# A projection's copy moved ahead of the row scaling, and two-partition rounded bias products, in a graph layer with a mixture of experts

## The diff under test

ScalarE copies the projection of tile i-1 in step i, behind the zeroing and ahead of the scaling of row i-2; before, it copied that of tile i-2 in step i, behind the sign. The biases, of b_line, b_nb and the gate, are loaded onto two partitions; on the first stands the bias rounded to fp32r, on the second what the rounding left, and the bias products take two rows of ones and these two rows in fp32r instead of one row in fp32. ScalarE and VectorE make the pair once, ahead of the token loop, and ScalarE waits for all weights there.

```diff
@@ -118,7 +118,8 @@
         before = sb("before", [P, P], bf16)
         ones_bf = sb("ones_bf", [P, P], bf16)
         ones8 = sb("ones8", [P, NBR], bf16)
-        ones_row = sb("ones_row", [1, P])
+        ones_two = sb("ones_two", [2, P])
+        ones_pair = sb("ones_pair", [2, P], f32r)
         zeros = sb("zeros", [P, CQ * ROW])
         slot_numbers = sb("slot_numbers", [NT + 1, C], f16)
         slot_pq = sb("slot_pq", [P, CQ])
@@ -127,8 +128,13 @@
         w_line_sb = sb("w_line_sb", [P, DC, D])
         w_nb_sb = sb("w_nb_sb", [P, DC, D])
         gate_sb = sb("gate_sb", [P, DC, E])
-        gate_b_sb = sb("gate_b_sb", [1, E])
-        bias_sb = sb("bias_sb", [1, 2 * D])
+        bias_sb = sb("bias_sb", [2, 2 * D + E])
+        bias_high = sb("bias_high", [2, 2 * D + E], f32r)
+        bias_low = sb("bias_low", [2, 2 * D + E], f32r)
+        bias_first = sb("bias_first", [2, 2 * D + E])
+        bias_pair = sb("bias_pair", [2, 2 * D + E], f32r)
+        first = sb("first", [2, 1])
+        second = sb("second", [2, 1])
         ws1_sb = sb("ws1_sb", [P, DC, I])
         ws3_sb = sb("ws3_sb", [P, DC, I])
         ws2_sb = sb("ws2_sb", [P, IC, D])
@@ -248,6 +254,7 @@
         c_pool = sem("c_pool")
         c_dve = sem("c_dve")
         weights_in = sem("weights_in")
+        bias_paired = sem("bias_paired")
         spare_out = sem("spare_out")
         ln_x_in = [sem(f"ln_x_in{s}") for s in range(LN_IN)]
         ln_stats_link = sem("ln_stats_link")
@@ -346,7 +353,7 @@
         ROUTE = 3
         STEPS = NT + LAG
         N_W = 11
-        N_POOLC = 12
+        N_POOLC = 14
         CHUNKS = NT // NQ
         x_ln = x.rearrange("(p q) d -> p q d", p=P)
         xn_ln = xn_d.rearrange("(p q) d -> p q d", p=P)
@@ -386,10 +393,10 @@
             for dst, src in ((w_line_sb, w_line_t), (w_nb_sb, w_nb_t), (gate_sb, gate_t),
                              (ws1_sb, ws1), (ws3_sb, ws3), (ws2_sb, ws2)):
                 sp.dma_start(dst[:, :, :], src.rearrange("(k p) n -> p k n", p=P)).then_inc(weights_in, 16)
-            sp.dma_start(gate_b_sb[:, :], gate_b.rearrange("(a n) -> a n", a=1)).then_inc(weights_in, 16)
-            for part, src in enumerate((b_line, b_nb)):
-                sp.dma_start(bias_sb[:, part * D:(part + 1) * D], src.rearrange("(a n) -> a n", a=1))\
-                  .then_inc(weights_in, 16)
+            for r in range(2):
+                for part, src in enumerate((b_line, b_nb, gate_b)):
+                    sp.dma_start(bias_sb[r:r + 1, part * D:min((part + 1) * D, 2 * D + E)],
+                                 src.rearrange("(a n) -> a n", a=1)).then_inc(weights_in, 16)
 
             sp.dma_start(rows_d[T:T + C, :].rearrange("(p q) n -> p (q n)", p=P), zeros[:, :])\
               .then_inc(spare_out, 16)
@@ -479,7 +486,7 @@
             pool.memset(ident[:, :], 0.0).then_inc(c_pool, 1)
             pool.memset(before[:, :], 1.0).then_inc(c_pool, 1)
             pool.memset(ones_bf[:, :], 1.0).then_inc(c_pool, 1)
-            pool.memset(ones_row[:, :], 1.0).then_inc(c_pool, 1)
+            pool.memset(ones_two[:, :], 1.0).then_inc(c_pool, 1)
             pool.memset(zeros[:, :], 0.0).then_inc(c_pool, 1)
             pool.wait_ge(c_pool, 5)
             pool.affine_select(out=ident[:, :], in_=ident[:, :], compare_op=ALU.not_equal, fill=1.0,
@@ -488,6 +495,10 @@
             pool.affine_select(out=before[:, :], in_=before[:, :], compare_op=ALU.is_gt, fill=0.0,
                                base=0, pattern=[[1, P]], channel_multiplier=-1).then_inc(c_pool, 1)
             pool.iota(slot_numbers[:, :], pattern=[[1, C]], base=0, channel_multiplier=0,
+                      allow_small_or_imprecise_dtypes=True).then_inc(c_pool, 1)
+            pool.iota(first[:, :], pattern=[[0, 1]], base=1, channel_multiplier=-1,
+                      allow_small_or_imprecise_dtypes=True).then_inc(c_pool, 1)
+            pool.iota(second[:, :], pattern=[[0, 1]], base=0, channel_multiplier=1,
                       allow_small_or_imprecise_dtypes=True).then_inc(c_pool, 1)
             pool.iota(slot_pq[:, :], pattern=[[P, CQ]], base=0, channel_multiplier=1,
                       allow_small_or_imprecise_dtypes=True).then_inc(c_pool, 1)
@@ -605,6 +616,9 @@
                                           scale=ln_rstd[:, c % 2, q:q + 1], bias=ln_shift[:, c % 2, q:q + 1])
                 last.then_inc(ln_written, 1)
             act.wait_ge(c_pool, N_POOLC)
+            act.wait_ge(weights_in, 16 * 12)
+            act.activation(bias_high[:, :], bias_sb[:, :], ACT.Copy).then_inc(bias_paired, 1)
+            act.activation(ones_pair[:, :], ones_two[:, :], ACT.Copy).then_inc(bias_paired, 1)
 
             def zero_near(i):
                 if i.at_least(2):
@@ -623,12 +637,6 @@
             def step(i, valid):
                 if valid(-1):
                     sign(i.back(-1))
-                if valid(2):
-                    t = i.back(2)
-                    act.wait_ge(proj_done, t.n + 1)
-                    if t.at_least(1):
-                        act.wait_ge(z_read, t.n)
-                    act.activation(z_sb[:, :], ps_z[:, :], ACT.Copy).then_inc(z_copied, 1)
                 if valid(3):
                     t = i.back(3)
                     act.wait_ge(max_link, 2 * (t.n + 1))
@@ -657,6 +665,12 @@
                        .then_inc(diag_done, 1)
                 if valid(-1):
                     zero_near(i.back(-1))
+                if valid(1):
+                    t = i.back(1)
+                    act.wait_ge(proj_done, t.n + 1)
+                    if t.at_least(1):
+                        act.wait_ge(z_read, t.n)
+                    act.activation(z_sb[:, :], ps_z[:, :], ACT.Copy).then_inc(z_copied, 1)
                 if valid(2):
                     t = i.back(2)
                     act.wait_ge(shift_done, t.n + 1)
@@ -829,6 +843,14 @@
                 for _ in range(ROOT):
                     one()
             dve.wait_ge(c_pool, N_POOLC)
+            dve.wait_ge(bias_paired, 2)
+            dve.tensor_tensor(bias_low[:, :], bias_sb[:, :], bias_high[:, :].bitcast(fp32), ALU.subtract)\
+               .then_inc(bias_paired, 1)
+            dve.tensor_scalar(bias_first[:, :], bias_high[:, :].bitcast(fp32), first[:, :], None, ALU.mult)\
+               .then_inc(bias_paired, 1)
+            dve.wait_ge(bias_paired, 4)
+            dve.scalar_tensor_tensor(out=bias_pair[:, :], in0=bias_low[:, :].bitcast(fp32), scalar=second[:, :],
+                                     in1=bias_first[:, :], op0=ALU.mult, op1=ALU.add).then_inc(bias_paired, 1)
 
             rounds = dve.alloc_register("dve_more_rounds")
             dve.reg_mov(rounds, 0)
@@ -1147,7 +1169,8 @@
         @block.tensor
         def _(pe):
             pe.wait_ge(c_pool, N_POOLC)
-            pe.wait_ge(weights_in, 16 * 9)
+            pe.wait_ge(weights_in, 16 * 12)
+            pe.wait_ge(bias_paired, 5)
             pe.wait_ge(c_dve, 4)
 
             def count_full(i):
@@ -1196,7 +1219,7 @@
                     for h in range(DC):
                         pe.matmul(ps_scores, lhsT=xf_t[:, h, :], rhs=gate_sb[:, h, :],
                                   start=(h == 0), stop=False)
-                    pe.matmul(ps_scores, lhsT=ones_row[:, :], rhs=gate_b_sb[:, :], start=False, stop=True)\
+                    pe.matmul(ps_scores, lhsT=ones_pair[:, :], rhs=bias_pair[:, 2 * D:2 * D + E], start=False, stop=True)\
                       .then_inc(scores_done, 1)
                 if valid(-1):
                     count_full(i.back(-1))
@@ -1243,7 +1266,7 @@
                     pe.wait_ge(sums_copied, t.n + 1)
                     if t.at_least(1):
                         pe.wait_ge(z_read, t.n)
-                    pe.matmul(ps_z[:, :], lhsT=ones_row[:, :], rhs=bias_sb[:, :], start=True, stop=False)
+                    pe.matmul(ps_z[:, :], lhsT=ones_pair[:, :], rhs=bias_pair[:, 0:2 * D], start=True, stop=False)
                     for part, w in enumerate((w_line_sb, w_nb_sb)):
                         for h in range(DC):
                             last = pe.matmul(ps_z[:, part * D:(part + 1) * D], lhsT=sums_t[:, part * DC + h, :],
```

## The computation

```python
def _L0_gnn_ref(X, A, W_nb, b_nb, W_line, b_line, neibor_num):
    Ab = A > 0
    keep = Ab & (jnp.cumsum(Ab.astype(jnp.int32), axis=1) <= neibor_num)
    cnt = keep.sum(axis=1, keepdims=True).astype(X.dtype)
    nb_mean = (keep.astype(X.dtype) @ X) / jnp.maximum(cnt, 1.0)
    xj = jax.nn.leaky_relu(nb_mean @ W_nb.T + b_nb)
    xi = jax.nn.leaky_relu(X @ W_line.T + b_line)
    return xi + jnp.where(cnt > 0, xj, jnp.zeros((), X.dtype))
...
        scores = xf @ gate_w.T + adaptive_bias
        probs = jax.nn.softmax(scores, axis=-1)
        topw, topi = jax.lax.top_k(probs, K)
...
        shared = jax.nn.silu(xf @ ws1) * (xf @ ws3) @ ws2
        return (out + shared).reshape(B, S, D)
...
x = x + _L0_gnn_ref(_layernorm(x, axis=-1), adj, ..., 64)
x = x + _L0_ffn_ref(_layernorm(x, axis=-1)[None], ...)[0]
```

## The kernel as it stood

| what | value |
|---|---|
| median of three runs | 2532.93 us (2530.5 to 2534.11) |
| profiled execution, its own time | 2531.84 us |
| its span in the trace | 2529.5 us |
| TensorE busy, granted clock from 400 to 700 us | 240.26 of 300 us, 0.85 |
| VectorE busy in the same stretch | 253.61 of 300 us |
| ScalarE busy in the same stretch | 191.71 of 300 us |
| projection copy (ScalarE, L631) | 0.58 us each, 64 times |
| row scaling (ScalarE, L665) | 0.60 us each |
| sign (ScalarE, L619) | 7.11 us each; the first starts at 53.73 us |
| index search (VectorE, L852) | 8.69 us each |
| rounded product of 128x512 in the expert loop (L1281 to L1283) | 391 to 397 ns each |
| first TensorE instruction, behind the last bias load | 68.24 us |
| second adjacency block in SBUF, second sign starts | 81.15 us |

### One profiled run, no edit

How to read it: one execution, slowest core, us unless ns; L and a number is a source line. 1 busy time by engine, 2 the same in 40 slices (tenths; PEclk the granted TensorE clock), 3 DMA queues, 4 the chain that set the end, 5 groups by cost and what they waited for, 6 DMA issues and landing times.

```text
span 2529.5 us, 40353 instructions
## 1 busy us (share of the span) xinstructions
PE 2184.6 (86%) x11969; PEld 1733.3 (69%) x11969; DVE 1890.9 (75%) x4223; ACT 1504.6 (59%) x1987; POOL 1270.9 (50%) x1065
## 2 busy tenths in 40 slices
PE   0399939998399679899986999999999999999997
PEld 0266636665266356666665888888888888888886
DVE  6589969989699869899965766666666666666663
ACT  6577637776377467777733555555555555555553
POOL 0344444444445254454422656675656565656564
PEclk9888968888789778899887999999999999999998
DMA  8967737777367647677605666666666666666663
GB/s 348 403 240 297 288 131 282 286 295 285 135 266 297 235 165 312 260 306 302 267 29 172 154 157 155 157 155 159 151 158 152 158 152 158 154 157 154 158 151 36
DMA packets 211901, 523.24 MB, mean 207 GB/s; under 512 B 53154, under 2 KB 154977, under 8 KB 201430
## 3 DMA queue, kind: packets, MB, share of 16 engines
q1 hardware_dynamic: 134406, 428.08, 44.8%
q0 software_dynamic: 77184, 92.56, 19.6%
q10 hardware_dynamic: 80, 0.02, 0.0%
HBM read 510.74 MB, written 63.06 MB: 227 GB/s over the span
## 4 chain that ended last, share of the span: by engine, by line
PE 62%; ACT 12%; DVE 11%; issue 10%; DMA 3%; POOL 1%; DVEq 1%; POOLq 0%; SPq 0%; ACTq 0%
PE bank L1281 14%; PE bank L1283 14%; PE bank L1282 14%; ACT sign_sb L619 9%; PE bank L1209 4%; PE bank L1227 3%; PE bank L1316 2%; PE bank L1190 2%; PE bank L1249 1%; PE bank L1237 1%; PE bank L1197 1%; DVE lz_sb L929 1%; DVE idx_more L881 1%; DVE sign_sb L874 1%; PE bank L1173 1%
## 5 line engine op out<-in xcount | busy, mean ns | idle before, releaser
L507 POOL DMA_INDIRECT near<-xn_d,idx x512 | 517.4, 1010 | 652.0 <-DVE idx L852 418.6
L852 DVE FIND_INDEX8 idx<-ones,sign_sb 128x8 uint32<-128x8200 bf16 x64 | 556.3, 8693 | 0.3 <-issue 0.3
L619 ACT ACTIVATE sign_sb<-adj_sb,minus_half 128x8192 bf16<-128x8192 int32 x64 | 455.3, 7114 | 103.3 <-DVEq L901 82.5
L567 POOL DMA_INDIRECT gathered<-rows_d,slot_ids x256 | 282.5, 1103 | 413.2 <-DVE slot_ids L1077 324.1
L587 POOL DMA_INDIRECT out<-y_sb,add_ids x256 | 430.1, 1680 | 107.6 <-issue 86.1
L700 ACT ACTIVATE silu<-bank 128x512 f32<-128x512 f32 x256 | 152.0, 594 | 446.4 <-PE bank L1283 446.4
L1281 PE MATMUL bank<-slots_high,w_high 128*128 128x512 f32 x1024 | 406.9, 397 | 5.6 <-issue 3.7
L1283 PE MATMUL bank<-slots_high,w_low 128*128 128x512 f32 x1024 | 400.7, 391 | 0.0
L1282 PE MATMUL bank<-slots_low,w_high 128*128 128x512 f32 x1024 | 400.1, 391 | 0.0
L1096 DVE TENSOR_TENSOR eh_sb<-silu,bank 128x512 f32<-128x512 f32 x256 | 175.3, 685 | 262.7 <-ACT silu L700 262.7
L1227 PE MATMUL bank<-mean_diag,near 128*128 128x128 f32 x2048 | 250.4, 282 | 119.6 <-POOLq L541 112.2
(11 more groups left out here) (138 smaller groups left out, 3673.9 us busy)
## 6 DMA issues: line engine op xcount, KB each, us to landing
adj_sb<-in_adj SPq DMA_DIRECT2D x64, 4096.0 KB
w_sb<-in_w SPq DMA_DIRECT2D x192, 512.0 KB, 4.2
rows_d<-row SPq DMA_DIRECT2D x64, 160.0 KB, 1.8
sign_sb<-in_x SPq DMA_DIRECT2D x8, 1024.0 KB, 8.1
xn_d<-adj_sb SPq DMA_DIRECT2D x8, 1024.0 KB, 7.9
x_sb<-in_x SPq DMA_DIRECT2D x64, 128.0 KB
xn_sb<-xn_d SPq DMA_DIRECT2D x64, 128.0 KB
near<-xn_d,idx POOLq DMA_INDIRECT x512, 2.1
```

Source lines behind the costliest of these rows:

```text
L507: pool.indirect_dma_start(out=out_ap, out_offset=None, in_=xn_d, in_offset=bass.IndirectOffsetOnAxis(idx_ap, 0), bounds_check=T - 1, oob_i ...
L567: pool.indirect_dma_start(out=gathered[s][:, q, :], out_offset=None, in_=rows_d, in_offset=bass.IndirectOffsetOnAxis(slot_ids[t.slot(4)][: ...
L619: act.activation(sign_sb[:, i.slot(2), 0:T], adj_sb[:, i.slot(2), :], ACT.Sign, bias=minus_half[:, :], scale=1.0, accum_out=sign_sum[:, i. ...
L852: dve.max_index(idx[s][:, :], ones8[:, :], sign_sb[:, s, :]).then_inc(idx_ready, 1)
```

## Measured

The kernel now needs 0.76% less time.

The kernel took 2514.42 us (median of six runs, 2510.43 to 2522.13) against 2532.81 us before in the same comparison: ratio 0.9924, 95% interval 0.9909 to 0.9939. It is 18.4 us faster. The profiled execution took 2516.68 us, its span is 2515.0 us; before they were 2531.84 and 2529.5 us. The two traces so show 14.5 us of the difference of the medians.

What follows compares the result with a forecast made beforehand. The prediction took TensorE's alternating low-clock steps and VectorE's own step as the token loop's limits. From 2533 us it took 15 us for 57 steps and added 2 us at the start: 2520 us, range 2497 to 2552.

Steps and rivals of the forecast that it cites:

- VectorE's wait: Token loop: VectorE waits about 1.07 us a step for the copied projection; copying earlier removes it, at most about 60 us.
- the gap: TensorE, from the last projection product to the next step's transpose: 0.07 us becomes about 1.2 us.
- the slow step: TensorE's low-clock step in the token loop: 17.5 - 0.9 + 1.1 = 17.7 us.
- the bias product: TensorE, token loop: the bias product falls from 1.12 us to about 0.4 us.
- VectorE's own step: Token loop: VectorE's step falls to some 16.6 us, above TensorE's full-clock step of about 14.6 us.
- The loss beside TensorE's slow steps: VectorE adds the shared output only after a TensorE product, so loses about 0.6 us of its gain per slow step.
- The sum: Token loop: a pair goes from 34.2 to about 33.8 us; 57 steps at little less than 0.3 us give 15 us.
- the total: Whole kernel: 2533 - 15 + 2 = 2520 us, faster 0.55, same 0.12, slower 0.33.
- The strongest way to the other side: Token loop: the new 1.2 us gap behind slow steps holds TensorE's clock down in every step, 2560 us; slower 0.33.
- The gap's price: Token loop: the new gap adds 1.1 us to TensorE's low-clock step, against 0.9 us saved.
- The start: Before the token loop: the first sign waits for the weights, from 53.7 to about 69 us; 2 us booked.

## Looking back

### Why the prediction was right, and which of its terms missed

**The outcome.** 2520 us was forecast, in a range of 2497 to 2552 us, faster; 2514.4 us was measured, 18.4 us faster than before (ratio 0.9924, 0.9909 to 0.9939) where about 13 us had been forecast.

**The main cause** is that VectorE no longer waits for the projection's copy, while TensorE is short enough to let it run. The wait was 54.7 us in the stretch from 140 to 1230 us, and is gone; VectorE's step fell from about 17.2 us (17.58 and 16.86) to 16.08 us where it waits for nobody, its mean over the ordinary steps (those of 15.8 to 18.2 us) from 17.12 to 16.54 us, and the token loop is 21.3 us shorter. Neither half of the change does this. With the copy moved alone the kernel took 2533.7 us, the time of before (ratio 1.0001, 0.9987 to 1.0015): TensorE, with its long fp32 bias product and the new gap of 1.17 us, held runs of steps at 17.10 us. With the biases changed alone it took 2539.8 us, 7 us slower (1.0028, 1.0018 to 1.0038): VectorE went on waiting for the copy, 58.5 us in all. The prediction had said both: the copy removes VectorE's wait, and the cheaper bias products nearly pay for TensorE's gap (0.9 us against 1.1).

**Right: the gap.** It was put at about 1.2 us, 0.5 for the copy and 0.66 from the row's start to the transposition. It is 1.17 us in the traces, and the slow step, put at 17.7 us, is 17.87 us.

**Right in the main: the bias product.** Forecast to go from 1.12 us to about 0.4 us, it went to 0.50 us, and the next product starts 0.43 us behind it. The Trainium skill, FP8 and Floating Point Precision, section TensorE Precision Notes, says that true fp32 takes four passes through the array. The trace agrees in the direction only, with 0.43 us from start to start against 1.05 us before: the ratio here is 2.4, not four, and the new product has two rows where the old one had one.

**Mis-sized: VectorE's own step.** The prediction put it at 16.6 us and a pair of steps at 33.8 us. It is 16.08 us, and the pair is 33.2 us (17.87 + 15.35). The trace of before held the right figure: the mean step of 17.1 us less the wait of 1.07 us, both in the prediction, is 16.0 us. The loss beside TensorE's slow steps was mis-sized the other way: put at 0.6 us, it is about 1.1 us (17.16 against 16.08 us), and 17 of the 54 ordinary steps are longer than 16.7 us. The two errors partly cancel. The sum itself was loose: a pair that goes from 34.2 to 33.8 us gives 0.2 us a step and 11 us in 57 steps, not the 15 that were booked. The token loop gave 21 us. An idle VectorE addition of 0.41 us put into each step made the changed kernel 13 us slower, and VectorE's step 0.23 us longer, which shows that VectorE's own work sets the pace now in most steps.

**Right by chance in part: the total.** The prediction left out the loop over the experts, behind the token loop. Its code is unchanged, yet it takes 1184.7 us instead of 1176.7 us, because TensorE stalls a second time at each of its four turns, where it goes back for eight more experts (5.7 us in all), while it waits for nothing else that the profile shows. In the kernel with the biases alone it cost 10.6 us, in that with the copy alone 0.4 us: it belongs to the bias part of the change, and is why that alone makes the kernel slower. It hid over a third of the gain of the token loop. The token loop and the start together gave 19.4 us in the traces (21.3 less 1.9) where 13 had been forecast; the expert loop, to which nothing had been booked, took 8.0 us back, and so the total came near the forecast. What places the second stall is open.

**The strongest way to the other side** was that the new gap holds TensorE's clock down in every step. In the changed kernel it did not: from the second step on, the eight products of the shared expert behind a gap of 1.17 us took 3.70 us (granted clock 1.00). With the copy moved alone it did, in runs of steps: 5.40 us behind each 1.17 us gap (granted clock 0.68). So the danger was real. The two kernels differ in the bias part alone, so that part turned it away; by which of its effects on TensorE's step was not tried.

**The gap's price** was counted by the prediction as a loss of TensorE's slow step. No cost shows in the mean: with the copy put behind the row's scaling and its transposition the gap behind the slow step fell to 0.44 us and the kernel took 2513.1 us (ratio to before 0.9912, 0.9891 to 0.9934), the same within the measurement. The mean of VectorE's ordinary steps was 16.54 us in both.

**The start** was booked at 2 us, as the first sign waits for the weights (53.7 to 69.6 us). The first transposition of a row comes 1.9 us later. How much of it is the wait is not shown: over the kernels that have it this transposition stands at 123.8 to 126.1 us, in the two without it at 123.9 and 124.8 us.

**Not foreseen in the token loop.** In two steps of the changed kernel TensorE waited for late neighbour rows, 3.9 and 2.1 us, and VectorE then waited 6.5 and 3.0 us for TensorE: these steps took 22.72 and 19.12 us from search to search. Those 9.5 us are, by an estimate, most of what keeps the loop's gain at 21 us, where 0.58 us in each of 54 ordinary steps would give 31. In the first the last gather (599.63 us) went out 0.23 us before the 4 MB load of the next adjacency block, and TensorE waited until 608.69 us (timeline, 592 to 612 us):

```profile
599.63 0.99 POOL L518 DMA_INDIRECT near<-xn_d,idx  x1 [0.30 <-issue]
599.86 0.35 SPq L382 DMA_DIRECT2D adj_sb<-in_adj  x1
...
608.69 3.57 PE L1250 MATMUL bank<-mean_diag,near 128*128 128x128 f32 x15 [3.93 <-DMA near<-xn_d,idx]
```

In a plain step the same gather leads the load by 3.6 us (761.83 and 765.39 us), and the kernel before had no such wait from 140 us on. Nor had the kernels with the copy moved alone or with the biases alone after 200 us, while all four traces with both parts (the changed kernel, and it with the copy behind the row, with the padding, with the added VectorE work) have one or two such waits, of 1.2 to 5.4 us. That the load is what delayed the gather was read from the order of the two, not tried.

### What to carry to other kernels

Where two engines take turns as the limit of a loop, price a change on both: taking one engine's wait away gave nothing here until the other's step was shorter too, and shortening the other alone gave nothing either. A gap that one engine got cost nothing that could be measured while another, with a longer step, set the mean; read the distance between the starts of one instruction of each engine before a gap is put on the bill. Add up the stages that the change does not touch as well: an unchanged loop behind it can change its stalls.

### What the runs showed of the hardware

- An unchanged loop of 64 experts took 7 to 11 us more once the program held the other bias products. The page of the profile shows 88 packets with 1.44 MB on the instruction queue against 84 with 1.38 MB, 16.4 KB each. The Trainium skill, Advanced Engine Details and Errata, section ISA Cache, gives a cache line of 16 KB or 256 instructions; the size of the packets agrees. The four more loads go with four second stalls of 1.1 to 1.6 us, but none came in during one of these stalls, and 127 empty instructions at the start of TensorE's program left both as they were (2515.7 us), so what places the stall is not known.
- The same 1.17 us gap of TensorE was followed by products at the full clock of 2.4 GHz (3.70 us, granted clock 1.00) in one kernel and partly at 1.2 GHz (5.40 us, 0.68) in another whose bias product was 1.12 us long instead of 0.50.
- A VectorE instruction of 0.41 us between two that depend on each other lengthened the step by 0.23 us: the second of them started 0.93 us behind the first instead of 0.71 us.
- A gather of neighbour rows that went out 0.23 us ahead of a 4 MB load kept TensorE waiting until 9.1 us after its issue; from 140 to 1230 us the median gather landed 2.5 us after its issue.
